# Cross-attention on one Trainium2 core: TensorE issues the scores of two units, then the transposes of two units, in place of one and one

## The chip, the cores and the metric

The kernel runs on 1 core of one Trainium2 chip. The metric is the device time of one execution in microseconds (us). The kernel before takes 1339.19 us (median of 3 runs, 1338.99 to 1341.48).

## The reference, cut to what matters

The program is a two-layer decoder on an input of 4 x 256 rows of 256 numbers, with a context of 4 x 512 rows of 64. Layer 0 is channel attention, cross-attention, and a feed-forward stage with 8 experts and quantised weights; layer 1 is windowed attention, cross-attention, and a feed-forward stage with 32 experts. A layer norm stands behind each of the six. Only the two cross-attentions matter here. Per batch b and head h they compute

```
scores[q, l]  = query(b, h)[q, :] . key(b)[l, :]        q in 256, l in 512
probs         = softmax over l of scores
context[q, :] = sum over l of probs[q, l] * value(b)[l, :]
```

with 16 heads that share one key and one value per batch, and a product with the output weights behind that.

## The kernel before, in words

The code is written by hand for each engine's queue, with semaphores; each engine takes its instructions in the order written. A **unit** is the softmax of 128 query rows of one head and one batch against 512 context rows. There are 128 units per layer (`UNITS`), numbered i. Four units (two heads, two query halves) make a **group**. A unit goes through these steps:

- **S(i)**, TensorE, L732 and L733: two matmuls of 512 columns write the scores of a unit into one PSUM bank. The keys are split into a high and a low part, hence two. The banks rotate: three in layer 0 (`SB[0]`, L101), four in layer 1 (`SB[1]`). S(i) waits until the exponential that read the bank last is done: exp(i-3) in layer 0, exp(i-4) in layer 1 (L730, semaphore `x_exp`).
- **max(i)**, VectorE, L1255: the negated row maximum, straight from PSUM.
- **exp(i)**, ScalarE, L1786: the exponential with its row sum, from PSUM into one of six buffers `PR`.
- **recip(i)**, VectorE, L1260: the reciprocal of the sum. In VectorE's queue it stands behind max(i+2).
- **nrm(i)**, GpSimd, L1987: the probabilities times the reciprocal, in place.
- **T(i)**, TensorE, L740: four 128x128 transposes into PSUM bank 3 or 4 (i even or odd). T(i) waits for nrm(i) (L736) and for the copy that emptied its bank, copy(i-2) (L704 to L711).
- **copy(i)**, PSUM to SBUF: in layer 0 always ScalarE (L1779); in layer 1 ScalarE for even i, VectorE (L1267) for odd i. In ScalarE's queue copy(i-4) stands right ahead of exp(i).
- **C(g)**, TensorE, L751: the context product of a group, 16 matmuls of 256 columns. ScalarE copies its result out (L1772).

TensorE's loop runs over i, one unit a step: S(i), then T(i-4), and at each fourth step (i % 4 == 1) C of the group i // 4 - 2, which is the group of the units i-7 to i-4. So four transposed units and four units of scores stand between one C and the next. In this text **a** is the first unit whose scores follow a C; then i % 4 is 2 for a, 3 for a+1, 0 for a+2 and 1 for a+3. The order of one such **interval** (from the start of one C to the start of the next) is

```
C | S(a) T(a-4) S(a+1) T(a-3) S(a+2) T(a-2) S(a+3) T(a-1) | C
```

In layer 0, while i is below 80, VectorE and GpSimd also do the quantisation of expert weights, one piece per unit: VectorE after each unit's max and recip (L1290 to L1321), GpSimd after nrm for two units of every five (L1997 and L2003). In layer 0 the queries of the second half (L700) come before unit 64, and they wait for all exponentials so far. Layer 1 runs the units in two halves of 64, with a drained pipeline between them.

Of the kernel before, what the change touches and what calls it, by code (L numbers as in the profile page):

```python
# [25 lines left out]
P = 128  # L26
B, S, D = 4, 256, 256
# [3 lines left out]
KC = L // P  # L31
H, K, DQ = 16, 128, 192
NPAIR = H // 2
UNITS = B * NPAIR * 2 * 2
# [17 lines left out]
def program(nc, a, out):  # L52

    ctx = ExitStack()
    with ctx:
# [5 lines left out]
        def rat(kb, n):  # L61


            if (kb, n) not in rounded_buffers:
                with nc.sbuf_tensor(f"below_rounded{len(rounded_buffers)}", [P, int(kb * 256)], F32), \
                        nc.sbuf_tensor(f"rounded_at_{int(kb * 1024)}_{n}", [P, n], F32R) as t:
                    rounded_buffers[kb, n] = t[:, :]
            return rounded_buffers[kb, n]
# [4 lines left out]
        ps = [pp[i // 2][:, i % 2 * 512:(i % 2 + 1) * 512] for i in range(8)]  # L73

        def sem(name):
            return ctx.enter_context(nc.semaphore(name))

        def at(kb, n, dt=F32, pattern=None, **k):

            words = n if dt != BF16 else n // 2  # L80
            v = mem[:, int(kb * 256):int(kb * 256) + words]
            v = v if dt == F32 else v.bitcast(dt)
            return v.rearrange(pattern, **k) if pattern else v
# [5 lines left out]
        ident = at(204, P)  # L89
# [4 lines left out]
        KH, KL = ([rat(kb + 2 * b, L) for b in range(B)] for kb in (32, 192))  # L94
# [3 lines left out]
        QS = [rat(40 + 2 * h, B * S // 2) for h in range(H)]  # L98
        PW = at(72, NPAIR * D, pattern="p (g n) -> p g n", g=NPAIR)
        PR = [at(kb, L) for kb in (80, 82, 84, 86, 200, 202)]  # L100
        SB = [[1, 2, 7], [0, 1, 2, 7]]  # L101
# [49 lines left out]
        x_s, x_max, x_exp, x_nrm = sem("scores"), sem("neg_max"), sem("probs"), sem("probs_normed")  # L151
        x_rec, x_t, x_tev_a, x_tev_d = sem("sum_recip"), sem("probsT_psum"), sem("probsT_even"), sem("probsT_odd")
# [321 lines left out]
        def _(pe):  # L474
# [214 lines left out]
            def queries_layer0(half):  # L689
                pe.wait_ge(xT_ready, 4 * half + 4)  # L690
                if half == 0:
                    pe.wait_ge(fold_ev_0, FOLDS0)
                for p in range(NPAIR):
                    k = half * NPAIR + p
                    if p >= 3:
                        pe.wait_ge(x_qlo, k - 2)
                    elif half == 1:
                        pe.wait_ge(x_exp, UNITS // 2)
                    for c in range(DC):
                        mm = pe.matmul(ps[SB[0][k % 3]][:, :], NW[:, c, p * P:(p + 1) * P],  # L700
                                       XT[:, c, half * 512:(half + 1) * 512], start=c == 0, stop=c == DC - 1)
                    mm.then_inc(x_q, 1)

            def turned_probs_wait(lay, j, eng=pe):  # L704

                if lay == 0:
                    eng.wait_ge(x_tev_a, j + 1)
                elif j % 2:
                    eng.wait_ge(x_tev_d, j // 2 + 1)
                else:  # L710
                    eng.wait_ge(x_tev_a, UNITS + j // 2 + 1)  # L711

            def cross_attention(lay, first, end):


                u0, g0 = UNITS * lay, UNITS // 4 * lay
                for i in range(first, end + 8):
                    if i < end:
                        if i % (UNITS // 2) == 0:
                            if lay == 0:  # L720
                                queries_layer0(2 * i // UNITS)
                                if i == 0:
                                    early_weights(3)
                            pe.wait_ge(x_qlo, 16 * lay + 8 * (2 * i // UNITS) + 8)
                            pe.wait_ge(kvt_ev, B * lay + B)
                        g, qt, hh = i // 4, i // 2 % 2, i % 2
                        b, p = g // NPAIR, g % NPAIR
                        sb = SB[lay]
                        if i >= len(sb):
                            pe.wait_ge(x_exp, u0 + i + 1 - len(sb))  # L730
                        q = QS[2 * p + hh][:, (b % 2) * S + qt * P:(b % 2) * S + (qt + 1) * P]
                        pe.matmul(ps[sb[i % len(sb)]][:, :], q, KH[b], start=True, stop=False)  # L732
                        pe.matmul(ps[sb[i % len(sb)]][:, :], q, KL[b], start=False, stop=True).then_inc(x_s, 1)  # L733
                    j = i - 4
                    if first <= j < end:
                        pe.wait_ge(x_nrm, u0 + j + 1)  # L736
                        if j >= 2:
                            turned_probs_wait(lay, j - 2)
                        for k in range(KC):
                            mm = pe.transpose(ps[3 + j % 2][:, k * P:(k + 1) * P], PR[j % 6][:, k * P:(k + 1) * P], ident)  # L740
                        mm.then_inc(x_t, 1)
                    g = i // 4 - 2
                    if first <= 4 * g and i % 4 == 1:
                        b = g // NPAIR
                        turned_probs_wait(lay, 4 * g + 2)
                        turned_probs_wait(lay, 4 * g + 3)
                        if g >= 2:
                            pe.wait_ge(x_ctx, g0 + g - 1)
                        for k in range(KC):
                            for hh in range(2):  # L750
                                mm = pe.matmul(ps[5 + g % 2][64 * hh:64 * hh + 64, 0:S], KV[:, b * KC + k, 0, :],  # L751
                                               PT[g % 2][:, k, hh, :], start=k == 0, stop=k == KC - 1)
                        mm.then_inc(x_pv, 1)
# [22 lines left out]
            def early_weights(f):  # L776
                weights_turned(f, ps[1 if f < 3 else 3], [rndw[(2 * f + kk) % 4] for kk in range(2)], f)
# [364 lines left out]
            early_weights(0)  # L1142
            output_and_layernorm(0, channel_attention_out)
            cross_attention(0, 0, UNITS)
            output_and_layernorm(1, cross_attention_out(0), logits_layer0)
            experts_layer0()
# [6 lines left out]
            for half in range(2):  # L1153
                queries_layer1(half)
                if half == 1:
                    pe.wait_ge(e_pos, 1)
                cross_attention(1, half * UNITS // 2, (half + 1) * UNITS // 2)
                if half == 0:
                    pe.wait_ge(x_exp, UNITS + UNITS // 2)
                    for t in range(4):  # L1160
                        outputs_layer1(t)
# [1034 lines left out]
```

## Time and profile before

| | |
|---|---|
| median of 3 runs | 1339.19 us (1338.99 to 1341.48) |
| the profiled execution | 1339.69 us; its span, first to last instruction, 1337.4 us |
| TensorE busy | 1182.9 us, 88% of the span |
| VectorE, ScalarE, GpSimd busy | 870.8, 609.1, 426.0 us |
| mean granted TensorE clock | 0.945 of full speed |
| layer 0 cross-attention | about 120 to 346 us of the span, the second half's queries within it |
| layer 1 cross-attention | about 810 to 905 us and 995 to 1092 us |

A matmul's end in the profile is modelled, and matmuls overlap, so the distance from one start to the next says more than a duration. A weight load (PEld) is an instruction of its own ahead of each matmul. Where the weight load of a matmul had to wait, that wait stands in its idle time.

### The profile page before, as it was taken

The page shows a single profiled execution, that of the slowest core. Times are in us where ns is not written, and L with a number is a line of the kernel's source. Part 1 is how long each engine was busy: PE and PEld are TensorE (multiplying, and loading weights), DVE is VectorE, ACT ScalarE, POOL GpSimd, SP SyncE. Part 2 cuts the span into 40 slices and gives each one's busy share as a digit, 9 for nine tenths or more (in the row PEclk, how much of TensorE's full clock was granted, in tenths as well). Part 3 has the DMA queues.
Part 4 walks back from the last instruction along what each step waited for, and adds up shares of the span by engine and source line. Part 5 has one row for each costly group of instructions (what it writes and reads, how often), then busy time and mean ns, then how long its engine had stood idle before and what let it go on. Part 6 is the DMA issues. An engine that isn't in the chain of part 4 may idle for free.

```text
span 1337.4 us, 22874 instructions
## 1 busy us (share of the span) xinstructions
PE 1182.9 (88%) x7444; PEld 752.8 (56%) x7450; DVE 870.8 (65%) x2154; ACT 609.1 (46%) x1522; POOL 426.0 (32%) x569
## 2 busy tenths in 40 slices
PE   7687999899977887989999998999989992799995
PEld 3554665566753436646768435666336771466654
DVE  1587887765269898467763787665876744355553
ACT  1246777688263110247730016660237732466650
POOL 2152775454200000335540003440054424122232
PEclk9989999999987998989996999999989996899998
DMA  8054999000000100210002000000043035232215
GB/s 312 8 198 136 318 324 303 17 1 1 1 32 0 47 1 1 79 64 2 2 33 102 1 0 0 1 1 1 0 157 131 1 126 216 73 96 87 83 56 169
DMA packets 61170, 106.49 MB, mean 80 GB/s; under 512 B 5312, under 2 KB 49856, under 8 KB 57792
## 3 DMA queue, kind: packets, MB, share of 16 engines
q1 hardware_dynamic: 55040, 92.19, 20.3%
q0 software_dynamic: 3840, 10.75, 2.2%
q10 hardware_dynamic: 2176, 2.10, 0.5%
q8 instruction: 63, 1.03, 0.3%
q14 instruction: 51, 0.42, 0.1%
HBM read 57.44 MB, written 47.59 MB: 79 GB/s over the span
## 4 chain that ended last, share of the span: by engine, by line
PE 68%; DVE 19%; POOL 5%; issue 4%; DMA 2%; ACT 2%; SPq 0%; ACTq 0%; POOLq 0%; DVEq 0%
PE ps L751 9%; PE ps L740 7%; PE ps L1032 5%; PE ps L760 4%; PE ps L732 4%; PE ps L733 3%; PE ps L1089 3%; PE ps L1084 3%; POOL mem L1987 2%; PE ps L700 2%; PE ps L863 2%; PE ps L1107 2%; PE ps L1011 2%; PE ps L935 2%; DVE mem L1255 1%
## 5 line engine op out<-in xcount | busy, mean ns | idle before, releaser
L1987 POOL TENSOR_SCALAR mem<-mem 128x512 f32<-128x512 f32 x256 | 177.6, 698 | 310.0 <-DVE mem L1260 306.7
L1255 DVE TENSOR_REDUCE mem<-ps 128x1 f32<-128x512 f32 x256 | 175.3, 687 | 107.8 <-PE ps L733 99.5
L1786 ACT ACTIVATE mem<-ps,mem 128x512 f32<-128x512 f32 x256 | 177.0, 695 | 12.6 <-DVE mem L1255 8.9
L740 PE MATMUL ps<-mem 128*128 128x128 f32 x1024 | 159.8, 279 | 13.4 <-POOL mem L1987 12.6
L1779 ACT ACTIVATE mem<-ps 128x512 f32<-128x512 f32 x192 | 115.9, 605 | 92.0 <-PE ps L740 91.6
L740 PEld LDWEIGHTS ps<-mem 128*128 128x128 f32 x1024 | 118.8, 141 | 68.6 <-POOL mem L1987 49.6
L732 PE MATMUL ps<-rounded_at 128*128 128x512 f32 x256 | 124.5, 486 | 11.8 <-DVE rounded_at L1244 7.7
L751 PE MATMUL ps<-mem 128*64 128x256 f32 x1024 | 124.9, 386 | 2.4 <-ACT mem L1779 2.4
L1754 ACT ACTIVATE rounded_at<-ps 64x512 fp32r<-64x512 f32 x64 | 37.8, 591 | 180.3 <-PE ps L1013 169.2
L733 PE MATMUL ps<-rounded_at 128*128 128x512 f32 x256 | 102.5, 401 | 0.0
L1962 POOL TENSOR_SCALAR mem<-mem 128x1 f32<-128x1 f32 x48 | 9.5, 198 | 263.1 <-DVE mem L1195 248.9
L751 PEld LDWEIGHTS ps<-mem 128*64 128x64 f32 x1024 | 68.6, 137 | 40.8 <-issue 9.6
L2037 POOL DMA_INDIRECT parts<-mem x48 | 46.7, 972 | 125.0 <-DVE mem L1640 125.0
L1032 PE MATMUL ps<-mem 128*128 128x512 f32 x192 | 86.1, 598 | 0.4 <-DVE mem L1525 0.4
L732 PEld LDWEIGHTS ps<-rounded_at 128*128 128x128 f32 x256 | 49.2, 192 | 39.4 <-issue 23.6
L1244 DVE TENSOR_TENSOR rounded_at<-ps,rounded_at 64x512 fp32r<-64x512 f32 x64 | 44.1, 689 | 30.4 <-ACT rounded_at L1754 29.9
L2023 POOL TENSOR_TENSOR mem<-mem 128x512 f32<-128x512 f32 x48 | 48.9, 1039 | 46.6 <-DVE mem L1478 46.5
L1911 ACT ACTIVATE mem<-mem 128x640 f32 x48 | 35.4, 737 | 58.5 <-PE ps L1110 44.9
L1032 PEld LDWEIGHTS ps<-mem 128*128 128x128 f32 x192 | 35.3, 190 | 47.4 <-issue 38.0
L1192 DVE TENSOR_TENSOR mem<-ps,mem 128x256 f32<-128x256 f32 x40 | 16.9, 423 | 65.3 <-PE ps L760 50.7
L833 PE MATMUL ps<-mem 128*128 128x512 bf16 x250 | 57.0, 387 | 2.2 <-DVE mem L1407 0.9
L1869 ACT ACTIVATE mem<-ps,mem 128x128 f32<-128x128 f32 (+1 forms) x128 | 51.9, 424 | 15.2 <-DVE mem L1472 14.0
(280 smaller groups left out, 2618.1 us busy)
## 6 DMA issues: line engine op xcount, KB each, us to landing
slots<-mem SPq DMA_DIRECT2D x15, 2312.0 KB, 9.8
mem<-in_f_w_dram SPq DMA_DIRECT2D x16, 1024.0 KB, 10.5
mem<-slots SPq DMA_DIRECT2D x96, 68.0 KB, 2.1
mem<-in_f_w_dram SPq DMA_DIRECT2D x24, 256.0 KB, 3.1
mem<-in_x_wq_dram SPq DMA_DIRECT2D x2, 2048.0 KB, 13.3
mem<-in_x_wo_dram SPq DMA_DIRECT2D x2, 2048.0 KB, 8.5
mem<-parts SPq DMA_DIRECT2D x8, 256.0 KB, 7.0
mem<-parts ACTq DMA_DIRECT2D x8, 256.0 KB, 7.6
```

What stands on the lines that cost most here:

```text
L732: pe.matmul(ps[sb[i % len(sb)]][:, :], q, KH[b], start=True, stop=False)
L733: pe.matmul(ps[sb[i % len(sb)]][:, :], q, KL[b], start=False, stop=True).then_inc(x_s, 1)
L740: mm = pe.transpose(ps[3 + j % 2][:, k * P:(k + 1) * P], PR[j % 6][:, k * P:(k + 1) * P], ident)
L751: mm = pe.matmul(ps[5 + g % 2][64 * hh:64 * hh + 64, 0:S], KV[:, b * KC + k, 0, :], PT[g % 2][:, k, hh, :], start=k == 0, stop=k == KC - 1)
L760: mm = pe.matmul(bank, CT[lay][:, p, t * P:(t + 1) * P], PW[:, p, :], start=p == 0, stop=p == NPAIR - 1)
L833: mm = pe.matmul(ps[w % 4][:, :], QM[s % 2][:, e, c, t * P:(t + 1) * P], w13T[:, c, e * 512:(e + 1) * 512], start=e == c == 0, stop=e == E ...
L1032: mm = pe.matmul(ps[SB[1][q % 4]][:, :], AQ[:, c, (3 * p + ch) * P:(3 * p + ch + 1) * P], XT[:, c, half * 512:(half + 1) * 512], start=c = ...
L1255: dve.tensor_reduce(nmax[:, i % 8:i % 8 + 1], ps[SB[lay][i % len(SB[lay])]][:, :], AX.X, ALU.max, negate=True)\
L1779: act.activation(PT[g % 2][:, :, j % 2, (j // 2 % 2) * P:(j // 2 % 2 + 1) * P], ps[3 + j % 2][:, :].rearrange("p (k s) -> p k s", k=KC), A ...
L1786: act.activation(PR[i % 6], ps[SB[lay][i % len(SB[lay])]][:, :], ACT.Exp, bias=nmax[:, i % 8:i % 8 + 1], accum_out=esum[:, i % 8:i % 8 + 1 ...
L1869: last = act.activation(pr1[(2 * m + hh) % 6][:, c * w:(c + 1) * w], ps[2 * (m % 2) + hh][:, c * w:(c + 1) * w], ACT.Exp, bias=mx1[m % 4][ ...
L1987: pool.tensor_scalar(PR[i % 6], PR[i % 6], rinv[:, i % 8:i % 8 + 1], 1.0, ALU.mult, ALU.mult)\
```

## The change

TensorE's loop goes in steps of two units. Each step issues S(i) and S(i+1), then T(i-4) and T(i-3), and where a group is complete its C behind them (now at i % 4 == 0, which is the same place in the order, behind T(a-1)). What each instruction waits for stays as it is. No other engine's code changes. The order of an interval becomes

```
C | S(a) S(a+1) T(a-4) T(a-3) S(a+2) S(a+3) T(a-2) T(a-1) | C
```

```
-                for i in range(first, end + 8):
+                u0, g0, sb = UNITS * lay, UNITS // 4 * lay, SB[lay]
+
+                def scores(i):
+                    g, qt, hh = i // 4, i // 2 % 2, i % 2
+                    b, p = g // NPAIR, g % NPAIR
+                    if i >= len(sb):
+                        pe.wait_ge(x_exp, u0 + i + 1 - len(sb))
...
+                def probs_transposed(j):
+                    pe.wait_ge(x_nrm, u0 + j + 1)
+                    if j >= 2:
+                        turned_probs_wait(lay, j - 2)
...
+                for i in range(first, end + 8, 2):
                     if i < end:
...
+                        scores(i)
+                        scores(i + 1)
+                    if first <= i - 4 < end:
+                        probs_transposed(i - 4)
+                        probs_transposed(i - 3)
                     g = i // 4 - 2
-                    if first <= 4 * g and i % 4 == 1:
+                    if first <= 4 * g and i % 4 == 0:
```

The bodies of `scores` and `probs_transposed` are the statements of L726 to L741, unchanged.

## Rows read from the trace of the kernel before

**Rows 1.** Busy time by stretch: us, then PE, PEld, DVE, ACT, POOL, clock, DMA.
```profile
133.88:218.77 84.89, 78.42 (x523) 52.00 (x524) 69.77 (x166) 65.91 (x168) 60.73 (x72) 1.00 1.01 319
244.38:276.99 32.61, 30.48 (x202) 20.25 (x204) 24.22 (x58) 24.83 (x63) 23.29 (x28) 0.99 0.06 18
276.99:334.42 57.43, 57.43 (x403) 40.01 (x404) 30.93 (x82) 49.76 (x131) 27.88 (x41) 1.00 0.01 2
819.00:893.59 74.59, 74.59 (x521) 52.03 (x520) 52.29 (x131) 52.60 (x144) 35.43 (x53) 1.00 0.01 2
```

**Rows 2.** Waits in 133.88:218.77, 276.99:334.42 and 819:893.59: total us, times, longest.
```profile
PEld ps L740 <- POOL mem L1987: 16.5, 26, 1.4
...
PEld ps L740 <- POOL mem L1987: 4.8, 20, 0.3
...
PEld ps L740 <- POOL mem L1987: 6.3, 26, 0.3
```

**Rows 3.** Chain that ended last, two intervals of layer 0's first part.
```profile
177.40 0.49 DVE mem L1255
...
179.75 1.88 PE ps L751 x16
...
192.30 1.88 PE ps L751 x16
...
194.95 0.69 DVE mem L1255
...
196.58 1.26 POOL mem L2003
...
197.92 0.70 POOL mem L1987
```

**Rows 4.** Timeline, layer 0, one interval behind unit 85: start us, us, engine, line.
```profile
282.67 1.95 PE L751 MATMUL ps<-mem 128*64 128x256 f32 x16
...
284.55 0.19 PEld L732 LDWEIGHTS ps<-rounded_at 128*128 128x128 f32 x1 [0.39 <-issue]
...
285.12 0.60 PE L740 MATMUL ps<-mem 128*128 128x128 f32 x4
...
285.75 0.60 ACT L1779 ACTIVATE mem<-ps 128x512 f32<-128x512 f32 x1 [0.74 <-PE ps L740]
...
286.25 0.69 ACT L1786 ACTIVATE mem<-ps,mem 128x512 f32<-128x512 f32 x1
...
287.31 0.19 PEld L732 LDWEIGHTS ps<-rounded_at 128*128 128x128 f32 x1
...
287.87 0.61 PE L740 MATMUL ps<-mem 128*128 128x128 f32 x4
...
288.42 1.95 PE L751 MATMUL ps<-mem 128*64 128x256 f32 x16
```

**Rows 5.** Timeline, layer 0's first units.
```profile
120.99 0.39 PE L732 MATMUL ps<-rounded_at 128*128 128x512 f32 x1
...
121.46 0.39 PE L732 MATMUL ps<-rounded_at 128*128 128x512 f32 x1
...
121.91 0.69 ACT L1786 ACTIVATE mem<-ps,mem 128x512 f32<-128x512 f32 x1 [1.92 <-DVE mem L1255]
...
122.74 0.19 PEld L732 LDWEIGHTS ps<-rounded_at 128*128 128x128 f32 x1 [1.10 <-ACT mem L1786]
```

**Rows 6.** The page's costliest groups: the transposes; count, then busy us, mean ns.
```profile
L740 PE MATMUL ps<-mem 128*128 128x128 f32 x1024 | 159.8, 279 | 13.4 <-POOL mem L1987 12.6
```

**Rows 7.** Timeline, the last two transposed units of layer 1.
```profile
1087.49 1.09 PE L740 MATMUL ps<-mem 128*128 128x128 f32 x8
```

**Rows 8.** Timeline, layer 1: its first units, then one interval's third transposed unit.
```profile
813.50 0.42 PEld L740 LDWEIGHTS ps<-mem 128*128 128x128 f32 x4 [1.08 <-POOL mem L1987]
...
823.25 0.42 PEld L740 LDWEIGHTS ps<-mem 128*128 128x128 f32 x4 [0.27 <-POOL mem L1987]
```

**Rows 9.** Timeline, layer 1, the last interval of the first half.
```profile
898.74 0.42 PEld L740 LDWEIGHTS ps<-mem 128*128 128x128 f32 x4 [0.48 <-POOL mem L1987]
```

More of the change, by code:

```diff
@@ L713, in cross_attention @@
             def cross_attention(lay, first, end):
-                u0, g0 = UNITS * lay, UNITS // 4 * lay
-                for i in range(first, end + 8):
+                u0, g0, sb = UNITS * lay, UNITS // 4 * lay, SB[lay]
[4 more added lines that the diff above has]
+                        pe.wait_ge(x_exp, u0 + i + 1 - len(sb))
+                    q = QS[2 * p + hh][:, (b % 2) * S + qt * P:(b % 2) * S + (qt + 1) * P]
+                    pe.matmul(ps[sb[i % len(sb)]][:, :], q, KH[b], start=True, stop=False)
+                    pe.matmul(ps[sb[i % len(sb)]][:, :], q, KL[b], start=False, stop=True).then_inc(x_s, 1)
+                def probs_transposed(j):
+                    pe.wait_ge(x_nrm, u0 + j + 1)
+                    if j >= 2:
+                        turned_probs_wait(lay, j - 2)
+                    for k in range(KC):
+                        mm = pe.transpose(ps[3 + j % 2][:, k * P:(k + 1) * P], PR[j % 6][:, k * P:(k + 1) * P], ident)
+                    mm.then_inc(x_t, 1)
+                for i in range(first, end + 8, 2):
                     if i < end:
@@ L725, in cross_attention @@
                             pe.wait_ge(kvt_ev, B * lay + B)
[L726 to L741, printed above, removed]
+                        scores(i)
[3 more added lines that the diff above has]
+                        probs_transposed(i - 3)
                     g = i // 4 - 2
-                    if first <= 4 * g and i % 4 == 1:
+                    if first <= 4 * g and i % 4 == 0:
                         b = g // NPAIR
```

## The prediction

> **What bounds the kernel now.** I read the busy time by stretch first, then the waits of the same stretches, then the chain that ended last, then single intervals of the timeline. The busy times [rows 1] show two regimes. From 276.99 to 334.42 us (layer 0 without quantisation) and from 819.00 to 893.59 us (layer 1) TensorE has no idle time: 57.43 us for 10 intervals and 74.59 for 13, that is 5.74 each. In layer 0's quantising part, 13 intervals take 84.89 us and 5 more take 32.61, 6.5 each, and TensorE has some idle time. The clock there stands at 1.00, the upper of its two levels (2.4 GHz). What TensorE waits for is nearly always nrm: 16.5 us of waiting weight loads in the first of these stretches, but only 4.8 and 6.3 in the later ones, never over 0.3 us at a time [rows 2]. The chain [rows 3] explains the slow intervals. One kind lasts 7.0 us (192.30 to 199.33; there are 7 of the 18): C, S(a), max(a), recip(a-2), nrm(a-2), a GpSimd piece of 1.26 us, nrm(a-1), T(a-1), C. In the other kind VectorE's pieces stand between max(a) and max(a+1) (177.40), and nrm(a-1) follows from there. The other 11 take (84.89 + 32.61 - 7 x 7.0) / 11 = 6.23 us each.
>
> **What the change moves.** No instruction is added or removed; of each two steps, S(odd) goes ahead of T(even). So S(a+1) and S(a+3) come earlier by one T, and T(a-4) and T(a-2) come later by one S. S(a), T(a-3) and T(a-1) keep their place. No DMA or queue of another engine is touched.
>
> **TensorE's own time: no change.** Scores back to back start every (121.46 - 120.99) / 2 = 0.23 us, so a second S right behind the first adds 0.46 [rows 5]. The first S after something else takes 0.57 from its weight load to the first transpose (284.55 to 285.12) [rows 4]. Eight transposes back to back take 1.09 us up to the modelled end of the last, whose own duration is 0.27 to 0.28 [rows 6, 7]; so eight loads take about 0.82 and a second T adds 0.42. The last T leads to C in 0.55 (287.87 to 288.42), C to the next S in 1.88 (282.67 to 284.55) [rows 4]. The hidden load that a lone T has behind each S is lost once per pair and won back by the second S: 0.9 us per unit in either order. I put 0 here, with 0.05 per interval either way.
>
> **Layer 0: a new wait, the main term.** S(a+3) needs exp(a), since there are three score banks, and exp(a) stands behind copy(a-4) in ScalarE's queue, which needs T(a-4). Before, with time 0 at S(a)'s weight load at 284.55 [rows 4]: T(a-4) starts at 0.57, its copy at 1.20 (285.75), exp(a) at 1.70 (286.25). A score matmul follows the start of the exponential it waits for by 0.83 (121.91 to 122.74) [rows 5], so exp(a) lets S(a+3) go at 2.53. TensorE came to S(a+3) at 2.76 (287.31): 0.23 us to spare, and no wait. After, T(a-4) starts at 0.57 + 0.46 = 1.03, the copy at 1.66, exp(a) at 2.16, and S(a+3) may go at 2.99. TensorE is there much sooner, at about 2.1 (two S 1.03, two T 0.42 and 0.3, one S 0.3 to 0.5), and now stands for some 0.8 us, with T(a-2), T(a-1) and C queued behind the wait. Behind it come S(a+3) 0.57, T(a-2) 0.42, T(a-1) 0.55 and C 1.88: the interval is 2.99 + 3.42 = 6.41 in place of 5.74. Put otherwise, S(a+3) goes 0.23 later and one more T (0.42) stands behind it. This is 10 intervals, 10 x 0.67 = **+6.7 us**. Nothing else is late in such an interval: copy(a-3) is done at about 2.16 + 0.69 + 0.60 = 3.45, T(a-1) needs it at 2.99 + 0.57 + 0.42 = 3.98; ScalarE's 49.76 busy us in ten intervals leave it 1.4 us free in each of 6.41 [rows 1].
>
> **Layer 0 while quantising.** The 7.0 us intervals hang on S(a) and on GpSimd, and neither moves. In the new order T(a-1) could go at 3.98, but nrm(a-1) starts only at 197.92 - 192.30 - 1.88 = 3.74 and ends at 4.4 [rows 3]: the new wait is hidden, 0. The other 11 rise from 6.23 to TensorE's new 6.41: 11 x 0.18 = **+2.0 us**. The lower bound is 0 (the new wait wholly behind VectorE), the upper one 11 x 0.67 = 7.4 (wait and chain add up, as max(a+3) is later too and VectorE has more to do behind it). I take the value near the bottom, since these chains start at S(a), which stays.
>
> **Layer 1: small gains.** S(a+3) needs exp(a-1) there (four banks), which stands ahead of copy(a-4); no new wait. T(a-2) came 0.27 too early for nrm(a-2) [rows 8]; now one S stands ahead of it, and the wait goes. Its first weight load was then no longer hidden, which costs at most one load, 0.82 / 8 = 0.10; I take 0.07 per interval: with 13 intervals in each half, 26 x 0.07 = **-1.8 us**. T(a-1) would be late next: nrm(a-1) ends at about 3.0, its load comes at 3.2. At the start of each half S(5) stood behind T(0), which waited 1.08 us for nrm(0) [rows 8]; now it is issued in that time, and max, exp and nrm of the next units move up. I estimate half of one S and T, 0.5 us, twice: **-1.0 us** (bounds 0 and twice this). At the end of each stage (three) max(127) no longer waits for a T, and the last T waits, of 0.48 [rows 9], shorten by about 0.2: **-0.6 us**.
>
> **Sum.** 6.7 + 2.0 - 1.8 - 1.0 - 0.6 = +5.3 us. The profiled execution had 1339.69 us (span 1337.4, and 2.3 around it); the median of the runs is 0.5 lower, 1339.19. Against the median that gives 1344.5 us.
>
> **The rivals.**
>
> 1. Faster. S(a+1) ahead of T(a-4) lets VectorE reach max(a+1) up to 0.42 sooner, and with it recip(a-1), nrm(a-1), T(a-1), C. This would take 11 x 0.4 = 4.4 us off layer 0's first part, 0.7 off its second, and 3.4 off the rest as above: 1330.7. It decides only if exp(a) is there when TensorE comes to S(a+3), so if it starts before 1.3 after S(a)'s load in place of 2.16. For it: nrm is what TensorE waits for [rows 2]. Against it: at 1.66 the copy ahead of exp(a) only begins, and while quantising max(a+1) waits for VectorE's own pieces, not for TensorE [rows 3]. Chance 0.09.
> 2. No change. The wait at S(a+3) appears but costs little more than its 0.23, as the second T behind it is absorbed by waits that T(a-2) and T(a-1) had anyway [rows 2], and the gains cancel it: 10 x 0.23 + 0 - 3.4 = -1.1, 1338.1. It also holds the case that something keeps TensorE's real order as it was. Against it: after unit 85 those waits are 0.3 us at most and stand ahead of S(a+3), not behind. Chance 0.13.
> 3. Worse. The wait adds to the chains of the quantising part: 6.7 + 7.4 - 3.4 = +10.7, 1349.9. Chance 0.10.
> 4. The clock falls. TensorE now has eight transposes in a row and then a stand of 0.8 us, in each of ten intervals. At the lower level (1.2 GHz) score matmuls would start twice as far apart. If the clock were low for a third of these 64 us, TensorE would lose about half of that, 10 us: 1355. Against it: in the stretch from 133.88, with longer waits (up to 1.4 us) [rows 2], the clock is 1.00 throughout [rows 1]. Chance 0.03.
>
> "TensorE: Matmul & The Clock Gate" of the Trainium skill says (Part 4: PE-mode transpose) that transposes do not count as activity of the array for its clock the way matmuls do; by that rule bunched transposes speak for rival 4. The trace of before does not bear it out: layer 1, with four transposes in each unit, holds the full clock.
>
> "Perfetto Trace Analysis" of the Trainium skill (Matmul Optimizations) wants matmuls "back-to-back in batches", which speaks for this change. By that rule the sum would lose its first term and be the gains alone; the trace shows 0.9 us per unit for either order, and the wait is the reason against.
>
> **How the numbers follow.** The forecast as worked out has a chance of 0.65. Its own range is 1341.5 to 1348: the quantising part between 0 and 4, the gains between 1.5 and 5. The range for 8 in 10 adds part of rivals 2 and 3: 1339 to 1350. A measurement of this kernel can tell about 0.2%, 2.7 us, from no change. Slower by more than that: most of the forecast (0.60), rivals 3 and 4 (0.13), 0.73. Within: 0.05 of the forecast and 0.11 of rival 2, 0.16. Faster: rival 1 and a rest of rival 2, 0.11.
>
> **What would show it.** In the profile after: in layer 0 a wait of TensorE's weight load at `scores` for ScalarE's exponential, once per interval, 0.8 us; intervals behind unit 85 of 6.4 us; 7.0 us ones as before; 5.67 in layer 1 with no wait for nrm. It would be wrong if the interval behind unit 85 stayed at 5.74, which would need copy and exponential to be quicker after T than 0.63 and 0.50, or if layer 1 got slower, which would mean that pairs cost TensorE time of their own.

## The result and the profile after

The changed kernel takes 1346.07 us (median of 5 runs, 1344.13 to 1348.87), the kernel before 1339.19 in the same comparison: a ratio of 1.0053 with a 95% interval of 1.0040 to 1.0067. It is slower by 6.9 us. The profiled execution took 1346.17 us, with a span of 1343.9 and a mean granted clock of 0.942; before it was 1339.69, 1337.4 and 0.945. So the two profiled executions differ by 6.5 us, and the table below adds up to that.

Line numbers have moved: scores are now L724 and L725, transposes L732, the context product C L758. max is L1262, recip L1267, copy L1786, exp L1793 and nrm L1994.

Busy time by stretch, after. The four stretches are those of [rows 1], each from the start of the same C to the start of the same C, with the same columns:

```profile
134.99:221.15 86.16, 78.51 (x522) 54.10 (x524) 69.67 (x167) 64.36 (x169) 60.90 (x72) 1.00 1.00 316
247.64:280.65 33.01, 30.22 (x202) 20.79 (x204) 25.62 (x62) 24.98 (x66) 24.05 (x29) 1.00 0.06 18
280.65:344.68 64.03, 59.47 (x402) 41.70 (x404) 29.63 (x82) 50.08 (x131) 27.43 (x40) 1.00 0.01 1
828.57:902.41 73.84, 73.84 (x523) 55.22 (x524) 51.37 (x131) 52.15 (x144) 35.42 (x53) 1.00 0.01 2
```

The stretch behind unit 85 (the third row) has grown from 57.43 to 64.03 us, and TensorE is no longer busy for all of it: 59.47 of 64.03. The two quantising stretches have grown by 1.27 and 0.40. Layer 1's first half takes 0.75 us less. The clock is 1.00 in all four.

The waits of the first, third and fourth stretch (total us, times, longest):

```profile
PEld ps L724 <- ACT mem L1793: 13.4, 18, 0.9
...
PEld ps L732 <- POOL mem L1994: 3.0, 5, 0.6
...
PEld ps L724 <- ACT mem L1793: 8.9, 10, 0.9
...
PEld ps L724 <- ACT mem L1793: 0.4, 1, 0.4
```

Read this against [rows 2]. The transposes' wait for nrm has fallen from 16.5 us to 3.0 in the first stretch and is gone from the other two. In its place the load of a score matmul waits for the exponential: 10 times in the 10 **late intervals** (those behind unit 85), 0.9 us each. In layer 1 there is one such wait, of 0.4 us, in 13 intervals. A reader who looked only at the wait for nrm, which was the largest of TensorE's before, would call the change a success.

One late interval on the timeline (start us, us), to be laid beside [rows 4]:

```profile
286.97 1.95 PE L758 MATMUL ps<-mem 128*64 128x256 f32 x16
...
288.85 0.19 PEld L724 LDWEIGHTS ps<-rounded_at 128*128 128x128 f32 x1 [0.39 <-issue]
...
289.89 1.04 PE L732 MATMUL ps<-mem 128*128 128x128 f32 x8
...
290.53 0.60 ACT L1786 ACTIVATE mem<-ps 128x512 f32<-128x512 f32 x1 [1.40 <-PE ps L732]
...
291.02 0.68 ACT L1793 ACTIVATE mem<-ps,mem 128x512 f32<-128x512 f32 x1
...
291.85 0.19 PEld L724 LDWEIGHTS ps<-rounded_at 128*128 128x128 f32 x1 [0.89 <-ACT mem L1793]
...
292.42 1.03 PE L732 MATMUL ps<-mem 128*128 128x128 f32 x8
...
293.38 1.95 PE L758 MATMUL ps<-mem 128*64 128x256 f32 x16
```

Counted from the load of S(a) at 288.85, T(a-4) starts at 1.04, its copy at 1.68, exp(a) at 2.17, S(a+3) goes at 3.00 after a stand of 0.89, and the next C starts at 4.53. The stand is the new thing: two transposed units and C are queued behind it.

The chain that ended last names the same path (start us, us, what):

```profile
288.92 0.43 PE ps L724
...
290.06 0.89 PE ps L732 x8
...
291.02 0.11 ACT mem L1793
291.13 0.46 issue
291.60 0.21 ACT mem L1793
...
291.85 0.50 PE ps L724
...
292.58 0.87 PE ps L732 x8
```

Before, such an interval was on TensorE from end to end; now the chain leaves it for ScalarE's exponential, from 291.02 to 291.85.

**Where the 6.5 us came from**, by the starts of the same instructions in both traces:

| part of the span | before | after | change |
|---|---|---|---|
| start to S(0) of layer 0 | 120.42 | 122.07 | +1.65 |
| layer 0, S(0) to the C that opens the first stretch of [rows 1] | 13.46 | 12.92 | -0.54 |
| quantising, 13 and 5 intervals | 84.89 + 32.61 | 86.16 + 33.01 | +1.67 |
| second half's queries, between these two | 25.61 | 26.49 | +0.88 |
| 10 late intervals | 57.43 | 64.03 | +6.60 |
| end of layer 0's stage | 11.37 | 11.63 | +0.26 |
| from there to layer 1's first measured C | 473.28 | 472.26 | -1.02 |
| layer 1, two times 13 intervals | 74.59 + 74.66 | 73.84 + 73.84 | -1.57 |
| layer 1, first half's end, the next stage's work, second half's start | 111.63 | 109.38 | -2.25 |
| the rest | 257.45 | 258.27 | +0.82 |

The first, the fourth, the seventh and the last two rows lie mostly in stages that the change does not touch. Two of them can be read from the queries (L700), 32 matmuls for each half of layer 0's units. Those of the second half, before and then after:

```profile
224.35 13.98 PE ps L700 x32
...
227.19 15.68 PE ps L700 x32
```

The granted clock over them was 1.00 before and 0.89 after: 3.4 us of the time after stood at the lower level, which costs 1.70 us. The same happened in the first half's queries, from 103.8 us on, and it is all of the first row's +1.65: code that is the same in both kernels, so nothing that the change did. Of the fourteen traces of this document only that of the kernel before and one other have no such fall there.

The fourth row, +0.88, is another matter. It is +0.46, as TensorE stands longer in front of the second half's queries (2.17 us in place of 1.71; they wait for exp(63), the last of the half); +1.70 for the fall of the clock; and -1.28, as the trace before has 3.4 us at the lower level behind the queries, from 241.6 on, and the trace after has none. The 0.46 belongs to the change: in all seven traces of kernels with a pair behind C there and ScalarE's queue as before the stand is 2.17, and in the other seven 1.67 to 1.80. The fall of the clock within the second half's queries goes with it: it is in six of the seven traces with 2.17, and in none of the other seven. These are single executions and no experiment was made on it, so the cause is not shown, but it is not safe to call these 1.70 us noise.

### The profile page after: what moved, and what is told of

It reads as the page before. It is cut to its first block, busy times and chain, and to the rows that moved or that the text cites. A ratio compares the mean times of both kernels' runs of the same rounds, so it can differ in the third digit from the quotient of the medians.

```text
span 1343.9 us, 22874 instructions
## 1 busy us (share of the span) xinstructions
PE 1186.3 (88%) x7444; PEld 766.3 (57%) x7450; DVE 866.3 (64%) x2154; ACT 606.5 (45%) x1522; POOL 425.2 (32%) x569
## 3 DMA queue, kind: packets, MB, share of 16 engines
q8 instruction: 63, 1.03, 0.3%
## 4 chain that ended last, share of the span: by engine, by line
PE 70%; DVE 17%; issue 4%; POOL 4%; ACT 3%; DMA 1%; SPq 0%; POOLq 0%; ACTq 0%; DVEq 0%
PE ps L758 9%; PE ps L732 7%; PE ps L724 5%; PE ps L1039 5%; PE ps L767 4%; PE ps L725 3%; PE ps L1096 3%; PE ps L1091 3%; PE ps L700 2%; PE ps L870 2%; PE ps L1114 2%; PE ps L942 2%; PE ps L1018 2%; PE ps L1116 1%; POOL slots L2038 1%
## 5 line engine op out<-in xcount | busy, mean ns | idle before, releaser
L1994 POOL TENSOR_SCALAR mem<-mem 128x512 f32<-128x512 f32 x256 | 176.6, 698 | 317.7 <-DVE mem L1267 314.8
L1262 DVE TENSOR_REDUCE mem<-ps 128x1 f32<-128x512 f32 x256 | 173.6, 683 | 114.5 <-PE ps L725 113.2
L1793 ACT ACTIVATE mem<-ps,mem 128x512 f32<-128x512 f32 x256 | 178.0, 704 | 10.5 <-DVE mem L1262 7.1
L1786 ACT ACTIVATE mem<-ps 128x512 f32<-128x512 f32 x192 | 117.1, 611 | 101.9 <-PE ps L732 101.3
L732 PE MATMUL ps<-mem 128*128 128x128 f32 x1024 | 136.1, 274 | 4.6 <-POOL mem L1994 3.9
L724 PE MATMUL ps<-rounded_at 128*128 128x512 f32 x256 | 118.0, 461 | 24.9 <-ACT mem L1793 14.4
L732 PEld LDWEIGHTS ps<-mem 128*128 128x128 f32 x1024 | 118.7, 140 | 26.9 <-POOL mem L1994 9.4
L758 PE MATMUL ps<-mem 128*64 128x256 f32 x1024 | 124.6, 385 | 2.4 <-ACT mem L1786 2.4
L725 PE MATMUL ps<-rounded_at 128*128 128x512 f32 x256 | 102.6, 401 | 0.0
L758 PEld LDWEIGHTS ps<-mem 128*64 128x64 f32 x1024 | 68.4, 136 | 40.5 <-issue 9.7
L724 PEld LDWEIGHTS ps<-rounded_at 128*128 128x128 f32 x256 | 49.1, 192 | 69.8 <-ACT mem L1793 33.1
L1918 ACT ACTIVATE mem<-mem 128x640 f32 x48 | 35.4, 737 | 58.2 <-PE ps L1117 44.7
```

The lines of the kernel that those rows point to most:

```text
L1262: dve.tensor_reduce(nmax[:, i % 8:i % 8 + 1], ps[SB[lay][i % len(SB[lay])]][:, :], AX.X, ALU.max, negate=True)\
L1786: act.activation(PT[g % 2][:, :, j % 2, (j // 2 % 2) * P:(j // 2 % 2 + 1) * P], ps[3 + j % 2][:, :].rearrange("p (k s) -> p k s", k=KC), A ...
L1793: act.activation(PR[i % 6], ps[SB[lay][i % len(SB[lay])]][:, :], ACT.Exp, bias=nmax[:, i % 8:i % 8 + 1], accum_out=esum[:, i % 8:i % 8 + 1 ...
L1994: pool.tensor_scalar(PR[i % 6], PR[i % 6], rinv[:, i % 8:i % 8 + 1], 1.0, ALU.mult, ALU.mult)\
```

## The experiments

Each kernel below is the changed kernel but for its diff. Ratios are to the kernel before, which took 1339.7, 1338.97 and 1338.86 us (medians) in the three comparisons. "Late interval" is the distance from one C to the next behind unit 85, 5.74 before and 6.40 after; it is read from the chain and repeats within 0.02 us, so it tells theories apart that the total cannot.

### One layer at a time

The loop of the two kernels issues pairs in one layer, and one and one in the other (here for `l1_only`; cut):

```
                         scores(i)
-                        scores(i + 1)
+                        if lay == 1:            # l0_only: lay == 0
+                            scores(i + 1)
                     if first <= i - 4 < end:
                         probs_transposed(i - 4)
+                    if i < end and not (lay == 1):
+                        scores(i + 1)
+                    if first <= i - 4 < end:
                         probs_transposed(i - 3)
```

> Pairs in layer 1 alone, layer 0 in the old order (one and one). Theory (the loss is the wait of S(a+3) for exp(a) behind copy(a-4), which only layer 0 with its three score banks has): layer 0 as before the change, layer 1 as after it, 5.68 us per interval; the gains of layer 1 alone stay, 3 us off the kernel before: about 1336.2, ratio 0.998. Rival (pairs cost TensorE or its clock something of their own): 1339 or more.

> Pairs in layer 0 alone. Theory: all of the loss and none of the gains: intervals behind unit 85 of 6.40 us, those of the quantising part at least 6.40, layer 1 at 5.74; 9 to 10 us over the kernel before: about 1348.7, ratio 1.007. Rival: 1346, the changed kernel's time, if layer 1's gain was not real.

With pairs only in layer 1: 1335.83 us (12 runs), ratio 0.997 [0.9953, 0.9987], late interval 5.74. With pairs only in layer 0: 1349.25 us (6 runs), ratio 1.007 [1.0047, 1.0092], late interval 6.40. Both medians are within 0.6 us of what was expected. The chains of the two, pairs only in layer 1:

```profile
289.02 1.88 PE ps L762 x16
...
294.77 1.88 PE ps L762 x16
```

and pairs only in layer 0:

```profile
292.58 1.88 PE ps L762 x16
...
298.97 1.88 PE ps L762 x16
```

The change is thus two changes: a loss in layer 0 and a gain in layer 1, and neither needs the other.

### The exponential ahead of the copy in ScalarE's queue

If S(a+3) is late because exp(a) stands behind copy(a-4), putting exp(i) ahead of copy(i-4) should take the wait away. One kernel does so with pairs, a control with the order of before in both layers. The exponential's statements become a function (cut):

```
+                    if lay == 0:
+                        exponential()        # wait for max(i), then exp(i)
...
-                    if i < end:
-                        act.wait_ge(x_max, u0 + i + 1)
...
+                    if not (lay == 0):
+                        exponential()
```

> Pairs in both layers; in layer 0 ScalarE's queue has exp(i) ahead of copy(i-4) in place of behind it. This takes away what holds exp(a), the copy that waits for T(a-4), and leaves TensorE's order. Theory: exp(a) starts at about 1.5 us after S(a)'s load in place of 2.17, S(a+3) may go at 2.35, and TensorE gets there at 2.1: the wait of 0.89 falls to about 0.2 and the intervals behind unit 85 go from 6.40 to about 5.8; the kernel to about 1338, ratio 0.999. Rival (pairs themselves cost): intervals stay near 6.4 and the kernel near 1346.

> The control for pairs_exp_first: the kernel before, one and one in both layers, with exp(i) ahead of copy(i-4) in layer 0's ScalarE queue. Theory: there was no wait to take away, 5.74 per interval behind unit 85, 1339 plus or minus 1. Rival (ScalarE's order is worth something by itself): 2 us or more faster or slower.

Pairs: 1350.17 us (6 runs), ratio 1.0066 [1.0044, 1.0088], late interval 6.50. Control: 1352.98 us (6 runs), ratio 1.0114 [1.0085, 1.0142], late interval 6.50. Both expectations failed, and the control says why: this order of ScalarE's queue costs 0.76 us per interval by itself (5.74 to 6.50). The timeline of the kernel with pairs, one late interval:

```profile
304.30 0.19 PEld L724 LDWEIGHTS ps<-rounded_at 128*128 128x128 f32 x1 [0.39 <-issue]
...
305.80 0.69 ACT L1789 ACTIVATE mem<-ps,mem 128x512 f32<-128x512 f32 x1 [1.49 <-DVE mem L1266]
...
306.63 0.19 PEld L724 LDWEIGHTS ps<-rounded_at 128*128 128x128 f32 x1 [0.23 <-ACT mem L1789]
...
307.62 0.60 ACT L1800 ACTIVATE mem<-ps 128x512 f32<-128x512 f32 x1
...
308.37 0.63 PE L732 MATMUL ps<-mem 128*128 128x128 f32 x4 [0.53 <-ACT mem L1800]
```

The step that was meant to improve did: exp(a) starts 1.50 after S(a)'s load instead of 2.17, and S(a+3) stands for 0.23 instead of 0.89. But ScalarE now stands for 1.49 at max(a) with copies behind it in its queue. copy(a-3) starts at 3.32 (307.62) where it is done at about 3.45 in the changed kernel, and T(a-1), which shares its bank, waits for it. It is the first sign that a second wait lies close behind the first. The order of the queue only moves the lateness from the exponential to the copy.

### Four score banks in all of layer 0

A fourth bank lets S(a+3) wait for exp(a-1) in place of exp(a). In layer 0 that bank holds the quantisation's limits; these kernels keep them in SBUF, and the queries keep their three banks (`QB0`):

```
-        SB = [[1, 2, 7], [0, 1, 2, 7]]
+        SB, QB0 = [[0, 1, 2, 7], [0, 1, 2, 7]], [1, 2, 7]
...
-        limitw = [ps[0][:, 48 * i:48 * i + 48].rearrange("p (v b) -> p v b", v=3) for i in range(2)]
+        limitw = limita
```

> Pairs in both layers, and four score banks in layer 0 as in layer 1: bank 0 joins, the quantisation's limits that lay in it go to SBUF. Theory (the loss is a wait for a bank, S(a+3) for exp(a)): S(a+3) then needs exp(a-1) only, the wait is gone, intervals behind unit 85 are 5.68 us as in layer 1, and the kernel is at about 1335, ratio 0.997. Rival (pairs cost by themselves in layer 0, or ScalarE is the bound there, with all copies on it): intervals stay at 6 or more, and the kernel at 1342 or more.

> The control: four score banks in layer 0 with its old order one and one, pairs in layer 1 alone. Theory: 5.74 us behind unit 85 as with three banks, since there was no wait for a bank; the kernel within 1 us of l1_only, about 1335.8. If it is faster by 2 us or more, the banks alone are worth something in the quantising part.

Pairs: 1351.01 us (6 runs), ratio 1.0086 [1.0056, 1.0115], late interval 6.01. Control, one and one: 1346.59 us (12 runs), ratio 1.0053 [1.0034, 1.0072], late interval 5.74. Two misses at once, and they are different things.

**The late interval** came to 6.01 where 5.68 was expected. The timeline of the kernel with pairs:

```profile
297.49 0.19 PEld L724 LDWEIGHTS ps<-rounded_at 128*128 128x128 f32 x1 [0.38 <-issue]
...
300.31 0.60 ACT L1790 ACTIVATE mem<-ps 128x512 f32<-128x512 f32 x1
...
301.02 0.42 PEld L732 LDWEIGHTS ps<-mem 128*128 128x128 f32 x4 [0.34 <-issue]
...
301.61 0.20 PEld L762 LDWEIGHTS ps<-mem 128*64 128x64 f32 x4 [0.17 <-issue]
```

S(a+3) no longer waits. copy(a-3) runs from 2.82 to 3.42 after S(a)'s load, as the prediction has it for the changed kernel (done at 3.45), and T(a-1) now comes before it is done. Its load stands for 0.34 before it starts at 3.53. The profile puts that stand down to "issue", though it ends 0.11 after the copy; that the copy is what it waits for is shown only by the kernel with VectorE's copies further down. The 0.34 is all of the distance from 5.68 to 6.01.

**The total** missed by more than ten us, with and without pairs, so the moved limits cost time. Three VectorE lines read them. The one that they slow in the quantising stretch, in the pairs' kernel:

```profile
L1307 DVE SCALAR_TENSOR_TENSOR mem<-mem 128x512 f32<-128x512 f32 x10 | 13.9, 1394 | 0.0
```

and of the same line in the changed kernel, with the limits in PSUM:

```profile
L1303 DVE SCALAR_TENSOR_TENSOR mem<-mem,ps 128x512 f32<-128x512 f32 x10 | 6.7, 668 | 0.0
```

The mean duration doubles, 1394 ns against 668. An overlap on the timeline of the pairs' kernel:

```profile
154.33 1.28 POOL L2014 TENSOR_TENSOR mem<-mem 128x512 bf16<-128x512 f32 x1
...
154.36 1.81 DVE L1307 SCALAR_TENSOR_TENSOR mem<-mem 128x512 f32<-128x512 f32 x1
```

The instruction lasts longest when GpSimd works beside it, here 1.81 us. The stretch of the 13 quantising intervals grew from 86.16 us (the changed kernel) to 88.42, and in the control to 88.44 from 84.90 (pairs only in layer 1).

The limits also cost time ahead of the cross-attention, where other pieces of the quantisation are done. Layer 0's first scores came at 126.9 and 127.1 us in the two kernels, against 121.2 with pairs only in layer 1. TensorE stands there for VectorE's L1332, another line that reads the limits, in the kernel with pairs only in layer 1 and then in the pairs' kernel of this section:

```profile
68.64 1.04 PE L784 MATMUL ps<-mem 128*128 128x128 bf16 x8 [2.98 <-DVE mem L1332]
...
71.75 1.04 PE L784 MATMUL ps<-mem 128*128 128x128 bf16 x8 [6.14 <-DVE mem L1332]
```

From 20 to 105 us L1332 took 1477 ns in the mean here, and 687 with the limits in PSUM. In the control the first scores are 5.95 us later than with pairs only in layer 1: 3.3 of it stand here, 1.8 behind it, where L1332 is on the chain twice more with 1.47 and 1.64 us in place of 0.69, and 0.9 are the lower clock level, which lasts longer in the first half's queries. With the 3.5 of the quantising stretch that is 9.5 of what the control lost against that kernel, 10.8 us by the medians; the two traces are 6.1 apart, as some later stages ran faster in the control's. The limits' place was a confounder of this pair of experiments; the ones below leave it alone.

### Pairs at one place of the interval only

The 0.67 us of an interval should be made of two parts, the later T(a-4) and the T behind the waiting S(a+3). Here layer 0 issues a pair only right behind C (S(a), S(a+1)), or only ahead of it (S(a+2), S(a+3)); layer 1 has pairs in both.

```
-                        scores(i + 1)
+                        if lay == 1 or i % 4 == 2:      # before_c_only: i % 4 == 0
+                            scores(i + 1)
```

> Layer 1 in pairs; layer 0 in pairs only for the first pair behind C: S(a) S(a+1) T(a-4) T(a-3) S(a+2) T(a-2) S(a+3) T(a-1). Theory: exp(a) still lets S(a+3) go at 2.99, but TensorE now gets there at 2.7 with T(a-2) done before it: a wait of 0.3, and behind it 0.57 + 0.55 + 1.88; interval 5.99 in place of 5.74 and 6.40; the kernel about 2.5 us over l1_only, 1338.3.

> Layer 1 in pairs; layer 0 in pairs only for the second pair, ahead of C: S(a) T(a-4) S(a+1) T(a-3) S(a+2) S(a+3) T(a-2) T(a-1). Theory: T(a-4) keeps its place, so exp(a) lets S(a+3) go at 2.53 as before the change, TensorE gets there at 2.1: a wait of 0.4, and T(a-2), T(a-1) and C, 3.42 with S(a+3), are behind it; interval 5.95; the kernel about 2 us over l1_only, 1338. With after_c_only it splits the 0.67 of an interval into the later exponential (0.25) and the transposes behind the wait (0.2), which add up with the 0.2 to spare before.

Behind C only: 1340.25 us (12 runs), ratio 1.0014 [0.9993, 1.0034], late interval 6.01. Ahead of C only: 1336.44 us (13 runs), ratio 0.9977 [0.9963, 0.9991], late interval 5.93. The wait of the second, on its timeline:

```profile
304.98 0.19 PEld L724 LDWEIGHTS ps<-rounded_at 128*128 128x128 f32 x1 [0.42 <-ACT mem L1797]
```

The two intervals were expected at 5.99 and 5.95. A pair behind C makes exp(a) 0.46 later, of which 0.23 were to spare: S(a+3) goes some 0.23 later, and the interval grows by 0.27. A pair ahead of C leaves exp(a) where it was, but brings TensorE to S(a+3) 0.42 too early and puts one more T, 0.42, behind the wait. Of these 0.42 the spare 0.23 pays more than half, so that alone it costs 0.19. With both pairs the spare time is used up by the first, and the full 0.42 of the second comes on top: 0.23 + 0.42 is about the 0.66 of the full change, more than 0.27 + 0.19.

The totals came out 2 us above and 1.6 below the expected 1338.3 and 1338, each within half the width of its interval. Their distance from one another, 3.8 where 0.3 was expected, fits the queries: the kernel with a pair behind C has the stand of 2.17 and the fall of the clock there, the other has neither (26.48 against 25.10 us between the same C's).

### Bank and copies, behind unit 84 only

From unit 88 on the limits are no longer needed, so the fourth bank can be had there without moving them (S(88) also waits until the quantisation has done with it). The other suspect, ScalarE's copy, is taken away by giving odd units' copies to VectorE from unit 84 on, as layer 1 has it. Cut, with the numbers in place of the names `J4` (88) and `J0` (84):

```
+        def score_bank(lay, i):                 # late_4banks, late_both
+            if lay == 0 and i >= 88:
+                return [0, 2, 7, 1][(i - 88) % 4], 4
+            return SB[lay][i % len(SB[lay])], len(SB[lay])
...
-                    if lay == 1 and first <= j < end and j % 2 == 1:          # VectorE's copy
+                    if (lay == 1 or j >= 84) and first <= j < end and j % 2 == 1:     # late_dve_copies, late_both
...
-                    if first <= j < end and (lay == 0 or j % 2 == 0):         # ScalarE's copy
+                    if first <= j < end and (lay == 0 and j < 84 or j % 2 == 0):
```

> Pairs in both layers; layer 0 takes a fourth score bank (bank 0) from unit 88 on, when the quantisation has done with it; its limits stay in PSUM. Theory, as pairs_4banks corrected it (two waits stand one behind the other: S(a+3) for exp(a), and T(a-1) for copy(a-3) in the same ScalarE queue): behind unit 85 the first wait goes and the second comes out, 6.01 us per interval in place of 6.40; before it all as in the changed kernel. 10 x 0.39 = 3.9 us off the changed kernel, about 1342.2. If the bank were the whole cause: 5.68 and 1338.9. If the slower quantisation of pairs_4banks had made its late part slow: something else than 6.01.

> Pairs in both layers, three banks; from unit 84 on VectorE copies the odd transposed units of layer 0, as in layer 1. Theory: this takes the second wait alone, T(a-1) for copy(a-3), which lies hidden behind the first; exp(a) still stands behind copy(a-4): 6.40 per interval, no change against the changed kernel, 1346. If ScalarE's load is the bound: 5.7 to 6.0.

> The two together. Theory: both waits gone, 5.68 per interval as in layer 1, 9 intervals x 0.72 and one x 0.39 off the changed kernel, 6.9 us: about 1339.2. Rival (pairs cost layer 0 something else yet): above 5.75 per interval.

| kernel | median us (12 runs each) | ratio | late interval |
|---|---|---|---|
| fourth bank | 1341.21 | 1.0016 [1.0002, 1.003] | 6.01 |
| VectorE's copies | 1343.76 | 1.0035 [1.0017, 1.0052] | 6.40 |
| both | 1338.07 | 0.9998 [0.9982, 1.0013] | 5.68 |

All three late intervals came out as expected, to the hundredth. With VectorE's copies alone nothing moves, because the first wait stands, as large as ever:

```profile
300.58 0.60 ACT L1796 ACTIVATE mem<-ps 128x512 f32<-128x512 f32 x1 [1.94 <-PE ps L738]
...
301.90 0.19 PEld L730 LDWEIGHTS ps<-rounded_at 128*128 128x128 f32 x1 [0.89 <-ACT mem L1803]
```

(S(a)'s load was at 298.91, so S(a+3) goes at 2.99 again.) With the bank alone the first wait goes and the second stands, copy(a-3) being the ACT line here:

```profile
302.33 0.60 ACT L1799 ACTIVATE mem<-ps 128x512 f32<-128x512 f32 x1
...
303.04 0.42 PEld L741 LDWEIGHTS ps<-mem 128*128 128x128 f32 x4 [0.34 <-issue]
```

With both, VectorE copies at 301.38, right behind its recip, and eight loads of the transposes run through without a stand:

```profile
301.38 0.69 DVE L1293 COPY mem<-ps 128x512 f32<-128x512 f32 x1
...
301.88 1.03 PEld L747 LDWEIGHTS ps<-mem 128*128 128x128 f32 x8
```

So the stand of 0.34 that the profile called "issue" was the wait for ScalarE's copy. The two waits lie one behind the other on one in-order queue: the interval is 6.40, less 0.39 for the first, less 0.33 for the second.

The total of the kernel with VectorE's copies is 2.3 us below that of the changed kernel although its interval is the same. The stage's end accounts for 0.5 of it (its last two C's are 5.50 apart instead of 5.99). Its trace is also the one with the stand of 2.17 but no fall of the clock in the second half's queries, which gives 1.70 in that one execution; whether its other executions are like it is not on record. The intervals of the two ratios overlap, and the rest is open.

### The version that this leads to

In these runs pairs pay where TensorE is the bound and nothing else is late, so this kernel issues one and one in layer 0 up to unit 88, and pairs with the fourth bank and VectorE's copies behind it and in layer 1. To the diff above it adds (88 stands there as `J4`)

```
-                        scores(i + 1)
+                        if lay == 1 or i >= 88:
+                            scores(i + 1)
```

> The best that these parts promise: one and one in layer 0 up to unit 88, pairs with four banks and VectorE's odd copies behind it, pairs in layer 1. Theory: l1_only less 10 x 0.06 behind unit 85: about 1335.2, ratio 0.997, not to be told from l1_only.

It took 1332.94 us (median of 10 runs, 1330.9 to 1335.05), ratio 0.9955 [0.9939, 0.9971], late interval 5.68: 5.9 us below the kernel before and 13 below the changed one, and 2.3 better than expected. Against the kernel with pairs throughout (1338.07) it gains 5.1 us. In the traces 4.1 of them lie between the first C on the chain and the beginning of the late part (145.63 against 141.51 us): the quantising intervals give 1.96, all of it in the short kind, and the second half's queries 2.16 (24.33 us here, 26.49 there). Of the queries' part 0.46 is the shorter stand in front of them, 1.71 in place of 2.17; the other 1.70 is the clock, which did not fall within them in this trace and did in the other. Whether it repeats is open, as said above.

## Why the prediction was right

The prediction was 1344.5 us, the range 1339 to 1350, with 0.73 on slower by over 0.2%. Measured were 1346.07 us and 0.53% slower. The direction, the mechanism and the size of the main term held. That the total came within 1.6 us is in part luck: the parts that no term covers, the clock above all, are as large as that one by one, and they nearly cancel. Point by point:

- **TensorE's own time, 0.** Right as far as layer 1 shows it: an interval takes 5.68 us in place of 5.74 with the same work in it, and the 0.06 is found in the one T that had to wait. From the last score load ahead of it to the next score load it took 0.85 us before, and the T ahead of it, which did not wait, 0.79.
- **Layer 0's new wait, +6.7.** Measured +6.60 in ten intervals, 6.40 each against 6.41. Each of the five times worked out from [rows 4] and [rows 5] (1.03, 1.66, 2.16, 2.99, 4.53) came out within 0.02 us. The half-pair kernels show that it is made of the two parts that the prediction named, 0.23 later and one T more behind the wait.
- **Nothing else is late in such an interval.** True of the changed kernel, but it holds only there. copy(a-3) is done at 3.45 and T(a-1) needs it at 3.98, but only since the first wait has held T(a-1) back. Without that wait T(a-1) comes at about 3.2 and the copy is what it waits for: 6.01, not 5.68. The expectation for four banks repeated the mistake and missed by 0.33 per interval.
- **Quantising part, +2.0.** Measured +1.67. The eleven short intervals rose to 6.40 each, +2.00 in all as predicted. Of the seven of 7.0 us six stayed; the first one behind the queries took 6.83 in place of 7.13. That is not the change's doing: 6.83 is also what the last kernel above has there, with one and one. On the chain the long kind still runs through GpSimd, nrm and its piece, after as before:

```profile
161.16 1.88 PE ps L758 x16
...
164.75 0.69 POOL mem L1994
165.44 1.26 POOL mem L2010
...
166.79 0.70 POOL mem L1994
...
168.19 1.88 PE ps L758 x16
```

  and the short kind takes TensorE's new length:

```profile
181.56 1.88 PE ps L758 x16
...
187.96 1.88 PE ps L758 x16
```

- **Layer 1, -1.8.** Measured -1.57, 0.06 per interval. The wait of T(a-2) for nrm(a-2) is gone [rows 8], and with it the load that it had laid bare.
- **Starts of layer 1's halves, -1.0.** Measured -0.65 and -0.29, together -0.94. S(0) to the first C took 8.56 us in place of 9.21 in the first half. The other kernels bear it out where the clock was the same: at 1.00 there, 8.55 or 8.56 in four traces with pairs in layer 1 and 9.21 in two without. In the second half both traces have 3.4 us at the lower level just behind S(64).
- **Ends of the stages, -0.6.** The one term that had the wrong sign in one place. Layer 1's two ends gave -0.23 and -0.22, as predicted; layer 0's gave +0.26. There T(125) waits for copy(123) in ScalarE's queue, the same second wait as above, now without the first in front of it, since there are no scores left to hold TensorE back. The timeline of the changed kernel at that place:

```profile
349.30 0.60 ACT L1786 ACTIVATE mem<-ps 128x512 f32<-128x512 f32 x1
...
350.04 0.63 PE L732 MATMUL ps<-mem 128*128 128x128 f32 x4 [0.53 <-ACT mem L1786]
```

The terms as predicted sum to +5.3 (the forecast's own range is 1340.9 to 1348.4 by its bounds, where it says 1341.5 to 1348; nothing hangs on that); as measured to 6.60 + 1.67 - 1.57 - 0.94 - 0.19 = +5.6. The other 0.9 of the 6.5 is what no term covered, in the order of the table and without the parts named above: +1.65 ahead of any score, -0.54 at layer 0's start (a gain like that of layer 1's starts, which the prediction left out), +0.88 at the queries, -0.37, -1.73 and +1.04 in the stages between and behind the cross-attentions. What the prediction should have had is the 0.46 of the queries, which wait for exp(63) behind the same copies. The medians are 6.9 apart.

**The rivals.** The faster one needed exp(a) to start before 1.3 after S(a)'s load; it started at 2.17. "No change" needed the second T behind the wait to be absorbed: nothing absorbed it, since T(a-2) and T(a-1) waited for nothing (the wait for nrm is gone from the stretch). "Worse" needed wait and chain to add up while quantising, 11 x 0.67 = 7.4; it was 1.67. The clock did not fall where rival 4 had it: 1.00 in the stretch of ten intervals, with eight transposes in a row and a stand of 0.89 us in each. It did fall within the second half's queries, as said above, behind eight transposes and the stand of 2.17. "TensorE: Matmul & The Clock Gate" of the Trainium skill (Part 4: PE-mode transpose) says that a transpose doesn't count as TensorE being busy in the way a matmul does. The ten intervals don't bear it out; what part the transposes had in the fall at the queries no run here shows.

"Perfetto Trace Analysis" of the Trainium skill (Matmul Optimizations) asks for matmuls "back-to-back in batches" and for all eight PSUM banks in use. Neither is enough by itself here: with three score banks the batch costs 0.66 us per interval, with the fourth it still costs 0.27, and only with the fourth and the copies on two engines does it gain 0.06.

## What to carry to other kernels

When work is moved within an in-order queue, write down for each instruction behind the move when its releaser can be there, through the queue of the engine that releases it (four numbers from one interval of the timeline were enough), and then do the same sum with the first wait taken out: here a remedy for the first wait alone was worth 0.39 of the 0.72 us per interval that both are worth. Here bunching paid only where there were as many buffers between the engines as the bunch needs, and where the copies behind it came in time. The same edit was right in one stage and wrong in the other, so test a stage alone.

## What was not expected of the hardware

A VectorE operation with three operands (128 x 512, f32) whose small limits operand was moved from PSUM to SBUF took 1394 ns in the mean and up to 1.81 us, in place of 668 ns, in the quantising stretch, the longest with GpSimd at work beside it; nrm on GpSimd had a median of 1007 ns in that stretch, against 692. The gain of a freed PSUM bank was lost several times over. "SBUF — State Buffer" of the Trainium skill (SBUF: two separate sides) says that a VectorE operation with two SBUF inputs and a GpSimd operation that reads SBUF exclude one another on a shared pair of ports. These durations agree with it, in direction and in who is hit; no run here took GpSimd's work away to show it as the sole cause.

The stage ahead of layer 0's cross-attention ended at 120.4 to 122.7 us in eleven of the fourteen traces and at 126.9 to 127.1 in three. Two of the three are the kernels with the limits in SBUF, explained above. The third, pairs only ahead of C, has the changed kernel's code up to there. In its trace the granted clock stood at 0.50 from 60.4 to 87.7 us, in the kernel with pairs only in layer 1 from 58.2 to 71.8, and there at 1.00 behind that, up to 102.6. On its chain the matmuls of L653 and L655 take 0.62 us each at the lower level, and 0.37 in the other kernel. So the clock makes this one execution some 5 us longer; why it stayed low is open. It is almost as large as the effect that was studied here, which is why the intervals of the chain were used to tell the theories apart and the totals only to confirm them.
